# Second heads of each pair kept with exchanged sub-chunk rows in gated linear attention

### What is the reference?

```
q = (x @ Wq) * HK**-0.5;  k = x @ Wk;  v = x @ Wv           # 4 heads: keys of 64, values of 128
g = log_sigmoid(x @ gk_w1 @ gk_w2 + gk_b) / 16
def step(S, inp):                                            # for every token, S is 64 x 128
    qt, kt, vt, gt = inp
    S = exp(gt)[:, None] * S + kt[:, None] * vt[None, :]
    return (S, qt @ S)
o = rms_norm(o) * silu(x @ Wg);  y = o @ Wo
x = layernorm(x + y)
x = layernorm(x + ffn(x))                                    # w1, w2, h1, h2, w3
```

### What does the change do?

For the second head of a pair (par 1) the two sub-chunks change halves of the partitions in the scores, the values and the transposed k (`k_rows`). `attend_own`, whose operands and outputs both lay by sub-chunk and so used two of the four quadrants, then uses all four. To bring v into that order, the projection of the values takes for the second heads a window of x that begins 64 tokens later: rows 64 to 127 of that window belong to the next sequence, and x has 64 columns more, a copy of the first ones, for the last window. A value group is thus twelve products of 256 columns in place of six of 512. The transposes of k go from eight of 128 x 128 for a tile to eight of 64 x 128 for the first heads, and six of 64 x 128 and four of 64 x 64 for the second.

```diff
+TOKX = TOK + SUB
-        xs = a_("xs", [P, KC, TOK])
-        x_hi = a_("x_hi", [P, KC, TOK], F32R)
-        x_lo = a_("x_lo", [P, KC, TOK], F32R)
+        xs = a_("xs", [P, KC, TOKX])
+        x_hi = a_("x_hi", [P, KC, TOKX], F32R)
+        x_lo = a_("x_lo", [P, KC, TOKX], F32R)
-        kt = a_("kt", [P, G, C])
+        kt = a_("kt", [P, 2, G, SUB])
+        def k_rows(c, par):
+            return sub(c if par == 0 else NSUB - 1 - c)
+        def v_of(c, b, h):
+            hp, par = h // 2, h % 2
+            slot = b if par == 0 or c else (b - 1) % B
+            return v[k_rows(c, par), slot, par * D + hp * HV:par * D + (hp + 1) * HV]
+        def kt_of(c, b, h):
+            hp, par = h // 2, h % 2
+            slot = b if par == 0 or c else (b - 1) % B
+            return kt[k_rows(c, par), par, hp * B + slot, :]
...
+                if j < B:
+                    for par in range(2):
+                        at, cols = b * C + par * SUB, slice(off + par * D, off + (par + 1) * D)
+                        last = split_product(ps[:, bank, par * D:(par + 1) * D], [
+                            (x_hi[:, c, at:at + C], x_lo[:, c, at:at + C], wa_hi[:, c, cols], wa_lo[:, c, cols])
+                            for c in range(KC)])
...
-                            last = nc.tensor.matmul(ps[sub(c), bank_lev[l][par], g * (SUB // 2):(g + 1) * (SUB // 2)],
+                            last = nc.tensor.matmul(ps[k_rows(c, par), bank_lev[l][par], g * (SUB // 2):(g + 1) * (SUB // 2)],
...
-                            last = nc.tensor.matmul(ps[sub(c), bank_d[par], g * SUB:(g + 1) * SUB],
+                            last = nc.tensor.matmul(ps[k_rows(c, par), bank_d[par], g * SUB:(g + 1) * SUB],
...
-            def transpose_k(t, hp):
+            def transpose_k(t, par):
...
+                eye = ident[head(par), head(par)]
+                for hp in range(HP):
+                    for b in range(B):
+                        g = hp * B + b
+                        cols = slice(g * SUB, (g + 1) * SUB)
+                        if par == 0:
+                            last = nc.tensor.transpose(ps[:, bank_s[0], cols], k[head(0), g, :], eye)
+                        elif b < B - 1:
+                            window = k[head(1), g:g + 2, :].rearrange("p g c -> p (g c)")[:, SUB:SUB + C]
+                            last = nc.tensor.transpose(ps[:, bank_s[1], cols], window, eye)
+                        else:
+                            nc.tensor.matmul(ps[sub(0), bank_s[1], cols], k[head(1), g, sub(1)], eye, start=True, stop=True)
+                            last = nc.tensor.matmul(ps[sub(1), bank_s[1], cols], k[head(1), hp * B, sub(0)], eye,
+                                                    start=True, stop=True)
...
-                        last = nc.tensor.matmul(ps[sub(c), bank, cols], att[sub(c), par, g, :],
-                                                v[sub(c), b, h * HV:(h + 1) * HV], start=b % 2 == 0 and h < 2,
+                        last = nc.tensor.matmul(ps[sub(c), bank, cols], att[k_rows(c, par), par, g, :],
+                                                v_of(c, b, h), start=b % 2 == 0 and h < 2,
...
-                                    kt[sub(c), g, head(par)], v[sub(c), b, h * HV:(h + 1) * HV], start=True, stop=True)
+                                    kt_of(c, b, h), v_of(c, b, h), start=True, stop=True)
```

More of the change, by code:

```diff
@@ L47 @@
 TOK = B * C
+SUB = 64
+TOKX = TOK + SUB
 KC = D // P
@@ L50 @@
 G = HP * B
-SUB = 64
 NSUB = C // SUB
@@ L417, in feature_group @@
                     for c in range(KC):
-                        nc.tensor.matmul(ps[:, bank, :], gk1_a[:, c, :], x_hi[:, c, :], start=c == 0, stop=False)
-                        last = nc.tensor.matmul(ps[:, bank, :], gk1_b[:, c, :], x_lo[:, c, :], start=False,
+                        nc.tensor.matmul(ps[:, bank, :], gk1_a[:, c, :], x_hi[:, c, 0:TOK], start=c == 0, stop=False)
+                        last = nc.tensor.matmul(ps[:, bank, :], gk1_b[:, c, :], x_lo[:, c, 0:TOK], start=False,
                                                 stop=c == KC - 1)
@@ L428, in feature_group @@
                     last = split_product(ps[:, bank, :], [
-                        (wa_hi[:, c, off:off + P], wa_lo[:, c, off:off + P], x_hi[:, c, :], x_lo[:, c, :])
+                        (wa_hi[:, c, off:off + P], wa_lo[:, c, off:off + P], x_hi[:, c, 0:TOK], x_lo[:, c, 0:TOK])
                         for c in range(KC)])
@@ L437, in token_group @@
                 off = 2 * D if j < B else 4 * D
-                last = split_product(ps[:, bank_g[(7 + j) % 3], :], [
-                    (x_hi[:, c, b * C:(b + 1) * C], x_lo[:, c, b * C:(b + 1) * C],
-                     wa_hi[:, c, off:off + DV], wa_lo[:, c, off:off + DV]) for c in range(KC)])
+                bank = bank_g[(7 + j) % 3]
+                if j < B:
[5 more added lines that the diff above has]
+                else:
+                    last = split_product(ps[:, bank, :], [
+                        (x_hi[:, c, b * C:(b + 1) * C], x_lo[:, c, b * C:(b + 1) * C],
+                         wa_hi[:, c, off:off + DV], wa_lo[:, c, off:off + DV]) for c in range(KC)])
                 last.then_inc(g_done, 1)
@@ L496, in project_o @@
                     for h in range(H)]).then_inc(wo_done, 1)
-            def transpose_k(t, hp):
+            def transpose_k(t, par):
                 pe.wait_ge(lev_out, t * LEVELS + LEVELS)
[L500 to L503, removed]
+                wait_alone(pe, k_ready, t * LEVELS + LEVELS)
+                eye = ident[head(par), head(par)]
[8 more added lines that the diff above has]
+                            last = nc.tensor.transpose(ps[:, bank_s[1], cols], window, eye)
+                        else:
+                            nc.tensor.matmul(ps[sub(0), bank_s[1], cols], k[head(1), g, sub(1)], eye, start=True, stop=True)
+                            last = nc.tensor.matmul(ps[sub(1), bank_s[1], cols], k[head(1), hp * B, sub(0)], eye,
+                                                    start=True, stop=True)
                 last.then_inc(kt_done, 1)
@@ L634, in _ @@
             pe.wait_ge(warm_ready, 1)
+            warm = kt[:, 0, :, :].rearrange("p g s -> p (g s)")
             for _ in range(WARM_UP):
-                nc.tensor.matmul(ps[:, bank_s[1], :], kt[:, 0, :], kt[:, 0:B, :].rearrange("p b c -> p (b c)"),
+                nc.tensor.matmul(ps[:, bank_s[1], :], warm[:, 0:P], warm,
                                  start=True, stop=True)
@@ L851, in round_piece, with kt_evac @@
                 nc.scalar.activation(rounded[:, i % 2, :], stage[:, i % 2, :], ACT.Copy).then_inc(rounded_done, 1)
[L853 to L856, removed]
+            def kt_evac(t, par):
+                act.wait_ge(kt_done, t * HP + par + 1)
+                nc.scalar.activation(kt[:, par, :, :].rearrange("p g s -> p (g s)"),
+                                     ps[:, bank_s[par], :], ACT.Copy).then_inc(kt_out, 1)
             def tile(t, first=False, last=False):
@@ L1371, in _ @@
         def _(pool):
-            nc.gpsimd.memset(kt[:, 0:B, :], 0.0).then_inc(warm_ready, 1)
+            nc.gpsimd.memset(kt[:, 0, :, :], 0.0).then_inc(warm_ready, 1)
             nc.gpsimd.memset(gk1_a[:].bitcast(F32), 0.0)
@@ L1435 @@
     x = a["L0_attn_x"]
-    attn = rows(np.concatenate([a["L0_attn_Wq"], a["L0_attn_Wk"], a["L0_attn_Wv"], a["L0_attn_Wg"]], axis=1), KC)
+    wv = a["L0_attn_Wv"].reshape(D, HP, 2, HV).transpose(0, 2, 1, 3).reshape(D, DV)
+    attn = rows(np.concatenate([a["L0_attn_Wq"], a["L0_attn_Wk"], wv, a["L0_attn_Wg"]], axis=1), KC)
     flat = lambda w: w.reshape(P, -1)
@@ L1440 @@
     consts[:, P:] = np.tile(np.eye(SUB, dtype=np.float32), (NSUB, 1))
+    xT = x.reshape(B, NT, C, KC, P).transpose(1, 4, 3, 0, 2).reshape(NT, P, KC, TOK)
     sent = {
         "x": x,
-        "xT": x.reshape(B, NT, C, KC, P).transpose(1, 4, 3, 0, 2).reshape(NT, P, KC, TOK),
+        "xT": np.concatenate([xT, xT[:, :, :, 0:SUB]], axis=3),
         "w_attn": attn,
```

### What did one profiled run look like?

One profiled execution on the slowest core, in us unless ns is written; L12 is line 12 of the kernel. 1 busy time (PEld: TensorE's weight loads), 2 busy tenths in 40 slices (PEclk: granted clock), 3 DMA queues, 4 the chain that ended last, 5 costly groups with the idle time before them and its releaser, 6 DMA issues.

```text
span 1056.4 us, 23612 instructions
## 1 busy us (share of the span) xinstructions
PE 1020.5 (97%) x9464; PEld 846.7 (80%) x9464; DVE 620.0 (59%) x1187; ACT 442.0 (42%) x722; POOL 34.3 (3%) x66
## 2 busy tenths in 40 slices
PE   7879999999999979999999999999999999999997
PEld 4668787887878768888888888888888888888886
DVE  6567878888788877237337327336436425535534
ACT  3538666576765544125225215224313313423411
POOL 2010100001000000000000000000000000000000
PEclk9899999999999999999999999999999999999999
DMA  7691212112121170000000000000000000000000
GB/s 252 258 307 30 68 47 74 47 47 67 47 74 34 44 317 23 1 1 14 8 1 0 20 0 0 20 0 0 20 0 0 20 0 0 20 0 1 20 1 21
DMA packets 16951, 50.28 MB, mean 48 GB/s; under 512 B 1744, under 2 KB 10384, under 8 KB 16144
## 3 DMA queue, kind: packets, MB, share of 16 engines
q1 hardware_dynamic: 16912, 49.72, 13.7%
HBM read 45.52 MB, written 15.73 MB: 58 GB/s over the span
## 4 chain that ended last, share of the span: by engine, by line
PE 90%; DVE 4%; DMA 3%; issue 1%; ACT 1%; SPq 1%; DVEq 0%; ACTq 0%
PE ps L661 54%; PE ps L407 16%; PE ps L739 5%; PE ps L461 5%; PE ps L523 3%; PE ps L558 2%; DMA stage<-dw 1%; DMA dw<-in_w 1%; PE ps L539 1%; PE ps L486 1%; PE ps L503 1%; PE ps L567 1%; PE ps L473 1%; DVE rounded L1178 0%; PE ps L418 0%
## 5 line engine op out<-in xcount | busy, mean ns | idle before, releaser
L940 ACT ACTIVATE hf<-ps,scales 128x512 f32<-128x512 f32 x128 | 88.3, 690 | 342.0 <-PE ps L661 341.9
L661 PE MATMUL ps<-ha_hi,wh1r 128*128 128x512 f32 x512 | 200.0, 391 | 0.0
L661 PE MATMUL ps<-ha_lo,wh1r 128*128 128x512 f32 x512 | 199.3, 389 | 0.0
L661 PE MATMUL ps<-hb_lo,wh2r 128*128 128x512 f32 x512 | 199.2, 389 | 0.0
L661 PE MATMUL ps<-hb_hi,wh2r 128*128 128x512 f32 x512 | 199.2, 389 | 0.0
L1296 DVE CAST ha_hi<-hf 128x512 fp32r<-128x512 f32 x64 | 27.3, 427 | 158.3 <-ACT hf L940 158.3
L661 PEld LDWEIGHTS ps<-ha_hi,wh1r 128*128 128x128 f32 x512 | 96.1, 188 | 22.7 <-issue 1.9
L661 PEld LDWEIGHTS ps<-hb_hi,wh2r 128*128 128x128 f32 x512 | 96.1, 188 | 20.0
L661 PEld LDWEIGHTS ps<-hb_lo,wh2r 128*128 128x128 f32 x512 | 96.1, 188 | 19.9
L661 PEld LDWEIGHTS ps<-ha_lo,wh1r 128*128 128x128 f32 x512 | 96.1, 188 | 19.5
L1296 DVE CAST hb_hi<-hf 128x512 fp32r<-128x512 f32 x64 | 31.8, 497 | 126.9 <-ACT hf L940 126.9
(11 more groups left out here) (137 smaller groups left out, 1686.6 us busy)
## 6 DMA issues: line engine op xcount, KB each, us to landing
stage<-dw SPq DMA_DIRECT2D x32, 352.0 KB, 3.1
dw<-in_wh SPq DMA_DIRECT2D x2, 4096.0 KB, 29.1
xs<-in_xT SPq DMA_DIRECT2D x8, 512.0 KB, 3.8
xtok<-in_x SPq DMA_DIRECT2D x8, 512.0 KB, 3.8
wh1r<-dw SPq DMA_DIRECT2D x1, 4096.0 KB, 14.4
wh2r<-dw SPq DMA_DIRECT2D x1, 4096.0 KB, 13.2
out<-x SPq DMA_DIRECT2D x7, 512.0 KB, 2.9
dw<-in_w SPq DMA_DIRECT2D x1, 3072.0 KB, 15.1
```

The source lines that it names most:

```text
L661: last = nc.tensor.matmul(dst, as_is(w[:, c, m * P:(m + 1) * P]), as_is(half[:, c, :]), start=c == 0 and half is h_hi, stop=c == n - 1 and ...
L940: nc.scalar.activation(hf[:, m % 2, :], ps[:, m % 4, :], ACT.Gelu, scale=scales[:, layer + 1, m:m + 1]).then_inc(gelu_done, 1)
```

### How long did it take before?

| what | before |
|---|---|
| median of 3 runs (lowest to highest) | 1059.03 us (1056.99 to 1063.17) |
| profiled execution, its own time | 1058.53 us |
| its span in the profile | 1056.4 us |
| TensorE matmuls busy | 1020.5 us, 97% |
| VectorE, ScalarE busy | 620.0 us (59%), 442.0 us (42%) |
| share of TensorE in the chain that ended last | 90% |
| `attend_own` (L523), 512 matmuls of 64 x 128 columns, busy | 31.1 us |
| `attend_state` (L539) and `new_state` (L558), 512 matmuls each, busy | 19.3 us and 18.3 us |
| in the chain: six products of 512 columns (L407) at 289.66 us | 1.58 us |
| in the chain: twelve products of 256 columns (L407) at 278.63 us | 1.44 us |
| one tile, from one `diag` to the next | 255.26 to 300.00 us |

### What was predicted before the run?

TensorE always has work, but the square behind the decays and VectorE's row up to `diag` were taken to bound the gain: 4.5 us gained against 3.2 us of costs, 1.3 us net, 1057.5 us, 8 in 10 between 1051.5 and 1062.

### What happened to the run time?

Run time went up by 2.7%.

The kernel with the change takes 1088.51 us (1086.07 to 1091.88, 4 runs) against 1058.11 us for the kernel before in the same comparison: ratio 1.0272, with a 95% interval from 1.0242 to 1.0302. It is slower by 30 us, where 1057.5 us had been forecast. The profiled execution took 1086.07 us, its span is 1084.1 us.

What follows compares the result with a forecast made beforehand.

Steps and rivals of the forecast that it cites:

- some 0.05 us a group: Value groups: twelve 256-column products for six of 512 add this, half hidden in the wait for `diag`: 0.1 us a tile.
- 0.3 us a tile: Transposes of k on TensorE: eight take 0.87 us, eighteen half as wide estimated at 1.15 us, this much more.
- 1.4 us a tile less: `attend_own` on four quadrants: both halves of a tile some 0.7 us shorter, TensorE work down 11 us in eight tiles.
- little of it reaches the end: Two waits beside TensorE's work, for `heads_gate` and at `diag`, are closed to within 0.15 us; 4.5 us of gain remains.
- the square behind the decays: ScalarE: the square follows decays, not `attend_own`; it starts at 289.6 for 289.72, first `heads_gate` ends about 0.2 us earlier.
- forecast 0.5: Loop tiles: `diag` comes about 0.5 us earlier, an idle VectorE gap of 0.27 us closing too; counted 0.5 x 7.
- The costs where TensorE binds: Narrower transposes, 0.3 us a tile, and twelve value products a group, 0.1 us a tile: together 3.2 us.
- a gain of 1.3 us: Whole kernel: sum of the 4.5 us gained by earlier `diag` and the last tile, against 3.2 us of TensorE costs.
- the way to a slower kernel that was named: Narrow transposes cost as much each as wide ones, 2.0 us, 1.1 more a tile: 1064 us; slower had chance 0.12.

Runs made afterwards that it cites:

- the run that it forecast: Kernel with the change, 26 tiny matmuls (104 instructions) over four quadrants put once before the unchanged loop: 1058.01 us, ratio 0.9984 to the kernel before.
- The same 92 small passes: Kernel with the change, 46 tiny matmuls (184 instructions, two passes each) once before the loop: 1060.49 us in one quadrant, 1063.71 us over four.

### Why was the prediction wrong?

The main cause of the measured 30 us is that the head of TensorE's loop is fetched anew, and waited for, at each of the five jumps back. The change makes the loop 76 instructions longer, and where it lies in the program it then reaches half way into an eighth piece of 256 instructions (the place of the pieces is inferred from the standstills). That the place of the loop decides is shown: with 104 instructions put once in front of the unchanged loop, the kernel with the whole change took 1058.01 us, 30.5 us less; and the kernel before, moved by 152 instructions with nothing of the change, took 1105.04 us, 46 us more than at its own place. In the trace of the change a jump stands still for 4.1 to 4.4 us, the 24 products behind it run at half the granted clock and take 5.22 us in place of 3.07, and the tiles last 51.1 us where those of the kernel moved by 104 last 45.2 us. Five times 5.9 us is 29.5 us.

- The step that failed: the forecast priced the new products and transposes by their time on the array alone ("some 0.05 us a group", "0.3 us a tile") and took the passage from one pass of the loop to the next as it had been. That the added instructions lengthen a loop, and that this loop was held on the engine only because it ended where it did, was not among the terms nor among the ways to the other side. The profile before had the sign of it: 30 packets on the instruction queue, none of them between the loop's second pass and its end.
- Four quadrants for `attend_own`: right. TensorE was thought to have 1.4 us a tile less to do there; its busy time in `attend_own` went from 3.89 to 2.16 us a tile, 1.7 us less.
- That little of it reaches the end, as the square behind the decays and VectorE's row of work up to `diag` hold the same time: right. The kernel moved by 104, which has no standstill at a jump, has `attend_own` waiting for `heads_gate` and `diag` for the second one, 0.5 to 0.6 us each a tile, and the stretch from the last output projection to `diag` became 0.63 us shorter, forecast 0.5.
- The costs where TensorE binds were mis-sized: 0.4 us a tile forecast, 1.07 us measured. The transposes cost 0.62 us more and not 0.3, the products right behind them 0.23 us more, and the wait for the low part of the wider x grew by 0.24 us; the last two were left out. So a tile in the loop is 0.45 us longer, not shorter.
- Twelve value products of 256 columns in place of six of 512 were to add 0.05 us a group "by the table". The two times in the table of the kernel before, 1.44 us for twelve and 1.58 us for six, would have made a group 0.14 us shorter. Measured are 0.05 us a group more, so this number came out by luck, and a wait behind the products took it up.
- The kernel moved by 104 is 1.7 us faster than the kernel before (ratio 0.9984, interval 0.9970 to 0.9997), where a gain of 1.3 us had been forecast. That the two are near each other is luck: the tiles of the loop are 0.45 us longer each, and of the 3.5 us that its profile has less from the last tile's diagonals to the end, 3.2 us are less also in the kernel before moved by 152, without the change. What the change itself is worth, apart from where the code lies, is not shown.
- The range and the other side: the way to a slower kernel that was named, transposes 1.1 us a tile dearer, came to more than half (0.62 us, and 0.85 us with the products behind them), but this is not what made 1088 us.

The Trainium skill, "Runtime: NRT & Kernel Launch", section "Instruction fetch mechanics", says that instructions come in 16 KiB blocks of 256, and that a taken branch to a block outside of the current window waits for a DMA. The trace agrees on both: 16 KB packets, the same standstills again when the loop is moved by 256, and 4.0 to 4.7 us at each such jump. The same section puts the window at two pages; here a loop of about 1670 instructions goes round without one transfer, so for TensorE the measurement decides and the window is nearer to seven pieces. Its 128 KiB, 2048 instructions, for this engine are eight such blocks; here loops that reached half way into an eighth piece were fetched at every jump, so there too the measurement decides.

### What carries over to other kernels?

Before instructions are added to a long hardware loop, count them on that engine and look at the instruction queue: if it is silent while the loop goes round, the loop is held on the engine, and a few dozen instructions more can end that, here at 6 us for each pass. Conversely, a slowdown that shows as "issue" at the first instruction of the loop is tried by moving the loop, with a short lead-in where the engine waits anyway, before the change is given up. And work saved on an engine that is busy 97% of the span is worth only what the next chain beside it leaves: here two waits were closed to 0.15 us, and with the loop held again the kernel with the four-quadrant attention took 0.16% less, of which it is not shown how much is the attention and how much the place of the code.

### What did the runs show of the hardware?

- TensorE went round a loop of about 1670 and one of about 1746 instructions without any transfer of instructions when, counted from the piece of its head on, the loop ended at 6.91 pieces; at 7.22 one profiled execution had no standstill at a jump and another had two (50 packets, 3.0 and 3.3 us), at 7.50 all jumps stood still. The place of the edges is inferred from a second standstill and from the run that it forecast; by what rule a piece is dropped stays open.
- The standstill at a jump is 4.0 to 4.7 us though a packet takes about 1.2 us (an estimate: ten packets took 1.5% of the time of 16 DMA engines in 50.8 us); if the next edge follows closely, another 2.4 to 3.5 us come on top.
- After such a standstill the granted clock is 0.50 for 4.6 us of products: the idle time of the fetch is paid a second time, at the lower level of TensorE's clock (1.2 GHz).
- Standstills with nothing that releases them were there without a jump too: 2 to 4 us in the loop's first pass in every kernel but the one before, and in that one 1.1 and 1.9 us in the last tile. Their cause was not tried.
- The same 92 small passes took 7.7 us in one quadrant, at a granted clock of 0.69, and 1.59 us over four, at 1.00.
